# Linear attention with a ternary layer: denominators moved between two halves of a value projection, block-diagonal state, rounding on ScalarE, masks in two parts

### What does this kernel compute?

```python
xn = layernorm(x)
q, k, v = xn @ Wq.T, xn @ Wk.T, xn @ Wv.T          # split into 16 heads
phi_q, phi_k = elu(q) + 1, elu(k) + 1
kv = einsum('bhncd,bhnce->bhnde', phi_k, v)         # one state per chunk
S_prev, Z_prev = cumulated kv and phi_k.sum of the chunks before
A = where(tril, phi_q @ phi_k.T, 0)                 # within a chunk
num = A @ v + phi_q @ S_prev
den = A.sum(-1) + phi_q @ Z_prev + 1e-6
attn = (num / den) @ Wp.T + bp
xh = xn @ Hadamard512
scale = max(abs(xh)) / 7                            # per token
xq = clip(round(xh / scale), -8, 7) * scale
ffn = xq @ ternary(weight).T
out = x + attn + ffn
```

### Which lines change?

The denominators stand between two halves of the second value projection, and this projection ahead of the Hadamard products of tiles 2 and 3. The state is kept as block-diagonal tile: the key-value product writes into the diagonal blocks of a PSUM tile cleared once, and VectorE adds 256 columns instead of 128; GpSimd's `block_state` goes away. ScalarE multiplies and rounds in place of VectorE. The masks are two instructions of 1024 columns each in place of four of 512. On VectorE the first quantisation moves ahead of the butterflies of tiles 2 and 3, and the variance of the next layer norm behind the first masks. On GpSimd the second key addition moves ahead of the last butterflies.

```diff
 # GpSimd
-                block_state(0)
                 key_low(0)
 ...
                 keys_by_token(0)
+                keys_by_token(1)
                 for t in range(TILES):
                     last_butterfly(i, t)
+                keys_by_token(2)
                 if not last:
                     layer_norm_rstd(i + 1)
-                keys_by_token(1)
-                block_state(1)
-                keys_by_token(2)
+                keys_by_token(3)
                 y_low(0)
 ...
 # ScalarE
                 def round_off(j):
+                    act.wait_ge(u_small, 3 * (TILES * i + j + 1))
+                    act.activation(u_round[:, j, :], u_round[:, j, :], ACT.Copy, scale=u_inv[:, j:j + 1],
+                                   bias=ROUND).then_inc(u_ready, 1)
                     act.wait_ge(u_ready, TILES * i + j + 1)
 ...
+                values(1)
                 hadamard_odd(2)
                 hadamard_odd(3)
-                values(1)
                 move_residual()
 ...
 # VectorE, quantise and the order of the step
-                    dve.tensor_scalar(u_round[:, t, :], u_round[:, t, :], u_inv[:, t:t + 1], ROUND,
-                                      ALU.mult, ALU.add).then_inc(u_ready, 1)
 ...
                 dve.reciprocal(den[:], den[:]).then_inc(inv_ready, 1)
+                quantise(0)
                 butterfly(2)
 ...
                 butterfly(3)
-                if not last:
-                    layer_norm_variance(i + 1)
-                quantise(0)
 ...
+                def mask_scores(j):
+                    dve.wait_ge(a_full, TILES * i + j + 1)
+                    wait(dve, y_full, TILES * i + j)
+                    for b in range(2):
+                        dve.tensor_tensor(a_sb[:, 2 * b:2 * b + 2, :].rearrange("p m (h n) -> p h m n", h=HPB),
+                                          ps_r[:, :, 2 * b * CHUNK:2 * (b + 1) * CHUNK].rearrange("p h (m n) -> p h m n", m=2),
+                                          causal[:, :].unsqueeze(1).unsqueeze(1).broadcast_to([P, HPB, 2, CHUNK]),
+                                          ALU.mult).then_inc(a_ready, 1)
 ...
-                    dve.tensor_tensor(s_sum[:], ps_kv.rearrange("p (c n) -> p c n", c=KC),
-                                      s_sum[:], ALU.add).then_inc(s_ready, 1)
+                    dve.tensor_tensor(s_diag[:, (j + 1) % 2, :], ps_kv, s_diag[:, j % 2, :], ALU.add).then_inc(s_ready, 1)
 ...
-                for m in range(KC):
-                    mask_scores(0, m)
+                mask_scores(0)
+                if not last:
+                    layer_norm_variance(i + 1)
                 add_state(0)
                 quantise(1)
                 divide(0)
 ...
 # TensorE
                 project_v(0)
+                values_part(1, range(0, 2))
                 denominators()
+                values_part(1, range(2, KC)).then_inc(v_full, 1)
                 hadamard(2)
                 hadamard(3)
-                project_v(1)
 ...
 # key_values
-                            mm = pe.matmul(ps_kv[h * HEAD_DIM:(h + 1) * HEAD_DIM, m * HEAD_DIM:(m + 1) * HEAD_DIM],
+                            to = m * PAIR + h % 2 * HEAD_DIM
+                            mm = pe.matmul(ps_kv[h * HEAD_DIM:(h + 1) * HEAD_DIM, to:to + HEAD_DIM],
                                            k_tok[:, j, hc], v_tok[:, j, hc],
```

More of the change, by code:

```diff
@@ L72, in layer_kernel @@
         causal = sb("causal", [P, P], F32)
-        pair_block = sb("pair_block", [P, PAIR], F32)
         signs = sb("signs", [P, P], F32)
@@ L122, in layer_kernel @@
         a_sb = sb("a_sb", [P, KC, HPB * CHUNK], F32)
-        s_sum = sb("s_sum", [P, KC, HEAD_DIM], F32)
         s_diag = sb("s_diag", [P, 2, KC * PAIR], F32)
@@ L166, in layer_kernel @@
         ps_t, ps_o = bank("ps_t"), bank("ps_o")
-        ps_kv = ps_t[:, E // 2:E // 2 + KC * HEAD_DIM]
+        ps_kv = ps_t[:, 0:KC * PAIR]
         ps_p = [ps_r[:, h, :] for h in range(HPB)]
@@ L170, in layer_kernel @@
         ps_w = [ps_y[0], ps_y[1], ps_o[:], ps_t[:]]
-        ps_v, ps_u = [ps_p[2], ps_p[3], ps_o[:], ps_o[:]], [ps_o, ps_p[0], ps_o, ps_t]
+        ps_v, ps_u = [ps_p[2], ps_p[3], ps_o[:], ps_o[:]], [ps_o[:], ps_p[0], ps_o[:], ps_y[0]]
         def pairs(ps):
-            return ps[:, :].rearrange("p (a b n) -> p a b n", b=2, n=P)
+            return ps.rearrange("p (a b n) -> p a b n", b=2, n=P)
         w_loaded = [sem(f"w_loaded{i}") for i in range(5)]
@@ L219, in layer_kernel @@
         s_ready = sem("s_ready")
-        sdiag_ready = sem("sdiag_ready")
+        kv_clear = sem("kv_clear")
         den_full = sem("den_full")
@@ L344, in _ @@
             pool.memset(ones[:], 1.0).then_inc(const_pool, 1)
-            pool.memset(pair_block[:], 0.0).then_inc(const_pool, 1)
             pool.memset(den_sel[:], 0.0).then_inc(sel_ready, 1)
@@ L348, in _ @@
             pool.memset(carry_on[:], 1.0).then_inc(const_pool, 1)
-            pool.wait_ge(const_pool, 4)
+            pool.wait_ge(const_pool, 3)
             pool.memset(carry_on[:, 0:groups:per_batch], 0.0).then_inc(const_pool, 1)
@@ L352, in _ @@
                 rows = slice(h * HEAD_DIM, (h + 1) * HEAD_DIM)
-                pool.wait_ge(const_pool, 5 + h)
-                pool.memset(pair_block[rows, h % 2 * HEAD_DIM:(h % 2 + 1) * HEAD_DIM], 1.0).then_inc(const_pool, 1)
                 pool.wait_ge(sel_ready, 1 + h)
@@ L358, in _ @@
                             1.0).then_inc(sel_ready, 1)
-            pool.wait_ge(const_pool, 5 + HPB)
+            pool.wait_ge(const_pool, 4)
             pool.wait_ge(sel_ready, 1 + HPB)
@@ L437, in keys_by_token @@
                     pool.tensor_tensor(k_tok[:, j, :], kt_hi[:, j, :], kt_lo[:, j, :], ALU.add).then_inc(ktok_ready, 1)
[L439 to L447, removed]
                 def scale_ffn(j):
@@ L468, in step @@
                 keys_by_token(0)
+                keys_by_token(1)
                 for t in range(TILES):
                     last_butterfly(i, t)
+                keys_by_token(2)
                 if not last:
                     layer_norm_rstd(i + 1)
-                keys_by_token(1)
-                block_state(1)
-                keys_by_token(2)
+                keys_by_token(3)
                 y_low(0)
-                block_state(2)
                 scale_ffn(0)
-                keys_by_token(3)
                 y_low(1)
-                block_state(3)
                 scale_ffn(1)
@@ L643, in _ @@
         def _(dve):
-            dve.memset(s_sum[:], 0.0).then_inc(const_dve, 1)
+            dve.memset(s_diag[:], 0.0).then_inc(const_dve, 1)
             def layer_norm_stats(i, t):
@@ L723, in _ @@
                     dve.tensor_scalar(f_half[:, 1, :], f_scale[:], -0.5, None, ALU.mult).then_inc(f_done, 1)
-                    dve.wait_ge(const_pool, 7 + HPB)
+                    dve.wait_ge(const_pool, 6)
                     for c in range(KC):
@@ L731, in step @@
                 wait(dve, s_ready, 5 * i)
-                dve.tensor_scalar(s_sum[:], s_sum[:], carry_on[:, bass.ds(i, 1)], None, ALU.mult).then_inc(s_ready, 1)
+                dve.tensor_scalar(s_diag[:, 0, :], s_diag[:, 0, :], carry_on[:, bass.ds(i, 1)], None, ALU.mult).then_inc(s_ready, 1)
                 source = z_carry if first else z_last
@@ L784, in quantise @@
                     dve.reciprocal(u_inv[:, t:t + 1], u_max[:, t:t + 1]).then_inc(u_small, 1)
-                    dve.wait_ge(u_small, 3 * at + 3)
-                    dve.tensor_scalar(u_round[:, t, :], u_round[:, t, :], u_inv[:, t:t + 1], ROUND,
-                                      ALU.mult, ALU.add).then_inc(u_ready, 1)
                 butterfly(0)
@@ L798, in step @@
                 butterfly(3)
-                if not last:
-                    layer_norm_variance(i + 1)
-                quantise(0)
[L803 to L810, removed]
+                if first:
+                    dve.wait_ge(ternt_done, KC)
+                    dve.memset(ps_kv, 0.0).then_inc(kv_clear, 1)
+                def mask_scores(j):
[6 more added lines that the diff above has]
+                                          ALU.mult).then_inc(a_ready, 1)
                 def divide(j):
@@ L826, in add_state @@
                     dve.wait_ge(kv_full, TILES * i + j + 1)
-                    dve.wait_ge(sdiag_ready, TILES * i + j + 1)
                     dve.wait_ge(s_ready, 5 * i + j + 1)
-                    dve.tensor_tensor(s_sum[:], ps_kv.rearrange("p (c n) -> p c n", c=KC),
-                                      s_sum[:], ALU.add).then_inc(s_ready, 1)
+                    dve.tensor_tensor(s_diag[:, (j + 1) % 2, :], ps_kv, s_diag[:, j % 2, :], ALU.add).then_inc(s_ready, 1)
                 def next_low(t):
@@ L840, in step @@
                 divide(0)
-                for m in range(KC):
-                    mask_scores(1, m)
+                mask_scores(1)
                 add_state(1)
@@ L848, in step @@
                 divide(1)
-                for m in range(KC):
```

(35 more changed lines are left out.)

### What did one profiled run look like?

How to read it: one execution, slowest core, us unless ns; L and a number is a source line. 1 busy time by engine, 2 the same in 40 slices (tenths; PEclk the granted TensorE clock), 3 DMA queues, 4 the chain that set the end, 5 groups by cost and what they waited for, 6 DMA issues and landing times.

```text
span 2073.8 us, 62097 instructions
## 1 busy us (share of the span) xinstructions
PE 1977.8 (95%) x24146; PEld 1059.6 (51%) x24146; DVE 1760.1 (85%) x2890; ACT 1123.2 (54%) x1879; POOL 1449.3 (70%) x1257
## 2 busy tenths in 40 slices
PE   4999999999999999999999999999999999999998
PEld 3554555555555555555545555455555555555454
DVE  7888888988888988889888889888888888898885
ACT  4565545655555655555655456555556555556552
POOL 5677676767766776766776767677667767667765
PEclk9999999999999999999999999999999999999999
DMA  4544434433424433334334244334344333343332
GB/s 148 91 98 96 95 67 96 104 94 87 103 59 112 99 97 89 82 82 109 95 96 97 67 97 104 94 87 101 61 112 99 97 89 80 83 109 94 95 77 54
DMA packets 399754, 191.63 MB, mean 92 GB/s; under 512 B 355952, under 2 KB 356080, under 8 KB 399728
## 3 DMA queue, kind: packets, MB, share of 16 engines
q1 hardware_dynamic: 399728, 191.27, 39.0%
HBM read 72.68 MB, written 34.60 MB: 52 GB/s over the span
## 4 chain that ended last, share of the span: by engine, by line
PE 72%; DVE 17%; issue 6%; ACT 1%; POOL 1%; DMA 0%; DVEq 0%; POOLq 0%; ACTq 0%; SPq 0%
PE ps_o L904 25%; PE ps_r L904 20%; PE ps_r L1017 7%; PE ps_y L1055 6%; DVE phi_q L741 6%; PE ps_o L923 6%; PE ps_y L1027 4%; DVE z_cum L750 3%; DVE z_cum L761 3%; DVE stats L649 3%; PE ps_t L1043 2%; PE ps_y L958 2%; DVE phi_k L741 1%; ACT phi_e L557 1%; PE ps_t L904 1%
## 5 line engine op out<-in xcount | busy, mean ns | idle before, releaser
L552 ACT ACTIVATE phi_e<-ps_r,g_neg 128x512 f32<-128x512 f32 x256 | 176.0, 687 | 308.0 <-PE ps_r L904 305.9
L807 DVE TENSOR_TENSOR a_sb<-ps_r,causal 128x512 f32<-128x512 f32 x512 | 317.4, 681 | 17.8 <-PE ps_r L1017 14.8
L453 POOL TENSOR_TENSOR ffn<-ffn,ws_row 128x512 f32<-128x512 f32 x128 | 186.2, 1455 | 176.7 <-ACT ffn L531 176.7
L750 DVE TENSOR_TENSOR_SCAN z_cum<-phi_k,z_carry 128x512 f32<-128x512 f32 x128 | 270.8, 2116 | 8.1 <-DVE phi_k L741 0.6
L437 POOL TENSOR_TENSOR k_tok<-kt_hi,kt_lo 128x512 f32<-128x512 f16 x128 | 148.0, 1157 | 158.2 <-DMA kt_lo<-k_lo 158.2
L531 ACT ACTIVATE ffn<-ps_o,u_max 128x512 f32<-128x512 f32 x128 | 88.1, 688 | 303.8 <-PE ps_o L923 299.4
L431 POOL TENSOR_TENSOR k_lo<-phi_k,k_hi 128x512 f16<-128x512 f32 x128 | 231.5, 1828 | 0.6 <-ACT k_hi L540 0.6
L389 POOL TENSOR_TENSOR u_round<-u_pair 128x256 f32<-128x256 f32 x256 | 177.1, 730 | 66.0 <-DVE u_pair L771 66.0
L398 POOL TENSOR_TENSOR o_sb<-both,xb 128x512 f32<-128x512 f32 x128 | 206.4, 1613 | 12.9 <-DVE both L663 12.9
L458 POOL TENSOR_TENSOR y_lo<-y_sb,y_hi 128x512 f16<-128x512 f32 x128 | 148.2, 1158 | 93.3 <-ACT y_hi L595 93.3
L554 ACT ACTIVATE phi_z<-ps_r,phi_scale,g_qk 128x512 f32<-128x512 f32 x256 | 197.5, 771 | 0.0
(11 more groups left out here) (188 smaller groups left out, 4585.4 us busy)
## 6 DMA issues: line engine op xcount, KB each, us to landing
x_in<-in_L_attn_x_dram SPq DMA_DIRECT2D x32, 1024.0 KB, 5.5
z_cum<-den_rows SPq DMA_DIRECT2D x128, 256.0 KB, 4.6
out_dram<-o_sb SPq DMA_DIRECT2D x32, 1024.0 KB, 4.6
xt_hi<-xh SPq DMA_TRANSPOSE x128, 2.4
xt_lo<-xl SPq DMA_TRANSPOSE x128, 2.4
kt_hi<-k_hi SPq DMA_TRANSPOSE x128, 3.1
kt_lo<-k_lo SPq DMA_TRANSPOSE x128, 2.5
qt<-q SPq DMA_TRANSPOSE x128, 2.4
```

What stands on the lines that cost most here:

```text
L453: pool.tensor_tensor(ffn[:, j % 2, :], ffn[:, j % 2, :], ws_row[:], ALU.mult).then_inc(ffn_ready, 1)
L552: act.activation(phi_e[:, m % 2, :], ps_p[m % 2], ACT.Relu, scale=g_neg[:, w:w + 1]).then_inc(parts, 1)
L750: dve.tensor_tensor_scan(z_cum[:, m, :], phi_k[:, m, :], phi_k[:, m, :], z_carry[:, m:m + 1], ALU.add, ALU.bypass).then_inc(z_ready, 1)
L807: dve.tensor_tensor(a_sb[:, m, :].rearrange("p (h n) -> p h n", h=HPB), ps_r[:, :, m * CHUNK:(m + 1) * CHUNK], causal[:, :].unsqueeze(1).b ...
```

### How fast was the old version?

| | |
|---|---|
| time, median of 3 (lowest to highest) | 2076.74 us (2075.81 to 2076.95) |
| the profiled execution: time, span | 2075.52 us, 2073.8 us |
| granted TensorE clock, mean | 0.998 of full speed |
| busy: PE, DVE, POOL, ACT | 95%, 85%, 70%, 54% of the span |
| chain that ended last | PE 72%, DVE 17%, issue 6% |
| POOL block state (L443), x128 | 134.2 us busy, 1048 ns each |
| DVE product before the denominators (L761), in one group | 0.69 us; 1.44 us for the one that ran beside a GpSimd subtraction |
| DVE layer-norm variance of the next group, in one group | from 1021.95 to 1022.71 us |

### What was predicted before the run?

TensorE, busy 95% of the span, was taken to bound the kernel. A loss of 1.6 us in 31 groups, 50 us, on top of the time before gave 2126 us, range 2088 to 2148 us; chance of slower 0.78.

### What happened to the run time?

| | before | after |
|---|---|---|
| time, median of 4 runs (lowest to highest) | 2076.84 us (2075.81 to 2077.61) | 2143.74 us (2141.45 to 2145.34) |
| span of the profiled execution | 2073.8 us | 2142.0 us |
| busy: PE, DVE, POOL, ACT | 1977.8, 1760.1, 1449.3, 1123.2 us | 1979.3, 1746.8, 1296.1, 1197.8 us |

What follows compares the result with a forecast made beforehand.

Steps and rivals of the forecast that it cites:

- Both old gaps: TensorE's two waits per middle group, before denominators and first scores; closing both returns at most 1.75 us per group, 56 us.
- The one ahead of the scores: TensorE's wait of 0.73 us for ScalarE's copy of the second value tile, to be filled by the Hadamard products.
- The one ahead of the denominators: TensorE's wait of 1.02 us for VectorE's last product, to be filled by half of the second value projection.
- something that may happen: GpSimd's second key addition may hold up VectorE's last product, 1.44 us against 0.69 alone, making the loss about 2 us.
- The layer norm decides: The next group's layer norm comes later, delays ScalarE's fourth value copy, and the group ends 1.3 us later.
- The step that failed: On VectorE the variance, behind the first masks, ends near 1026.1 instead of 1022.7; first normalised tile near 1027.7 instead of 1025.54.
- The other terms: 1.60 us from GpSimd's power to ScalarE's first normalised tile, and 6.8 us from that tile to the fourth value copy.
- The strongest other way: The variance comes early enough for ScalarE to hide it; both gaps close, nothing opens: 2021 us; chance of faster 0.16.
- The rounding on ScalarE: One more rounding of some 0.7 us in ScalarE's queue between the first normalised tile and the fourth value copy.

### Why the prediction came out as it did

The forecast was 2126 us, slower by 50 us; the kernel took 2143.74 us, slower by 66.9 us. The direction and the queue that costs were foreseen; what makes the layer norm late was not, and that the size came near is in part luck.

**The main cause.** The kernel became slower because ScalarE's copies of the third and fourth value tile stand in its queue behind the next group's layer norm, and the change makes this layer norm come 3.18 us later in the group (first normalised tile, measured from the group's first Hadamard product). TensorE waits for these copies 51.5 and 44.5 us over the run, where it had no such wait. With these copies moved ahead in ScalarE's queue, along with a following cast and drain, and nothing else changed, the waits were gone and the kernel took 2044.39 us, 99.4 us less and 1.6% faster than the kernel before.

**Both old gaps can close.** The prediction gave 1.75 us in each group for them. The one ahead of the scores did close (23.5 us to none). The one ahead of the denominators went from 32.3 to 24.4 us only: GpSimd's second key addition, now directly behind the first, held up VectorE's last product (1.44 in place of 0.69 us). The prediction had this as something that may happen; the two additions take 2.71 us in all but the first of the 32 groups, and the wait comes 31 times. With this addition put back as well as the copies first, the wait was gone and the kernel took 2033.13 us. The trace agrees with the Trainium skill's page "SBUF — State Buffer", section "Who interferes with whom": a VectorE instruction with two SBUF inputs contends with a GpSimd instruction that reads SBUF; the product took 0.69 us with one such addition less, and 1.44 us with it.

**The layer norm decides.** Right as a mechanism, down to which two copies are late. The prediction let TensorE wait at the first ternary product alone, for the fourth copy; the larger wait, 51.5 us, is at the projection of the fourth value tile, for the third copy. Two more things were off.

The step that failed is the one that put the delay on VectorE alone ("Its variance moves on VectorE behind the first masks"). With the variance alone put back ahead of the masks the kernel still took 2136.06 us, and the first normalised tile came 0.23 us sooner, of 3.18. GpSimd was as late: its power started some 3.3 us later in the group than before. Of these, 1.94 us are its last butterflies, which end 12.83 us behind the group's first Hadamard product in place of 10.89; 1.16 us are the third key addition, now ahead of the power; and only 0.18 us are the wait for the variance. The last butterflies are late because TensorE makes the Hadamard products of tiles 2 and 3 behind the second value projection, which the prediction did not follow through to GpSimd: with this order alone put into the kernel before, the butterflies ended 1.16 us later, and so did the first normalised tile. Nearly all of the other 0.8 us goes with VectorE's product that the second key addition holds up: in the kernel with the copies first and this addition put back the butterflies ended at 12.10 us. With the variance and the power on GpSimd both put back the kernel took 2101.64 us, and the tile still came 1.86 us later than before. VectorE's way (variance done at 1063.56 us) and GpSimd's (key addition done at 1063.46 us) ended 0.10 us apart, so that by the trace either would have made the layer norm late without the other. Nothing in the prediction says that they should be equally long: that a sum over VectorE alone came near is luck.

The size was off too. The first masks were put 1.5 us sooner than before and came 0.78 us sooner (10.54 us behind the group's first Hadamard product in place of 11.32), since the second key addition held up VectorE's product ahead of them; with this addition put back and the copies first they came 1.51 us sooner, as forecast. From the end of the masks (1062.41) to that of the variance were 1.15 us, not 0.8: an instruction on four columns took 0.66 us. So the first normalised tile came 3.18 us later where 2.2 were expected, and the first ternary product 2.19 us where the estimate was 1.3 us, 2 with the key addition, and 1.6 taken. The key addition, counted at less than half, is thus most of what the forecast lacked. The other terms held: 1.51 us from the power to the first normalised tile (1063.63 to 1065.14 us; 1.60 expected), and 6.52 us from there to the start of the fourth copy (6.8).

**The strongest other way.** With both gaps closed and nothing opened, 2021 us were named. No run reached it; nearest came the kernel with the copies first and the second key addition back, at 2033.13 us, with 10.1 us of waits for the fourth copy left.

**The rounding on ScalarE.** It counted as 0.7 us in the queue. With the rounding put back on VectorE the kernel took 2132.42 us: the wait of the ternary product fell from 44.5 to 21.1 us, 0.75 us in each group, and the other did not fall.

### What carries over to other kernels?

When a result is made later on one engine, look at what stands behind its consumer in the consumer's queue: in the changed kernel a normalised tile at 1000.00 us, which TensorE used from 1025.34 us on, held up two short copies that TensorE needed at once. Put work that frees a PSUM bank ahead of work that waits for a late input, and only then close gaps on the busy engine. Before a delay is put on one engine, check whether a second one arrives at the same time: here undoing the one on VectorE alone gave back 7.7 of 66.9 us. And when products change places on TensorE, follow what becomes of their results on every engine: here two Hadamard products that came 2.36 us later in the group delayed GpSimd's last butterflies, and with them the layer norm.

### What did the runs show of the hardware?

Instructions of VectorE with almost no work can be long beside GpSimd. `mean_neg`, a `tensor_scalar` on 128x4, took 0.16 us in every group of the changed kernel. With the copies first and the second key addition moved behind the butterflies, where it runs beside two such additions, it took 1.20 us in ten of the 32 groups and 0.16 us in the others; in the kernel before it took 0.77 us in 23 groups and 0.16 us in nine. VectorE and GpSimd in one of the ten groups:

```profile
1010.62 1.20 DVE L640 TENSOR_SCALAR mean_neg<-mv 128x4 f32<-128x4 f32 x1
```

```profile
1009.52 2.27 POOL L432 TENSOR_TENSOR k_tok<-kt_hi,kt_lo 128x512 f32<-128x512 f16 x2
```

It ends at 1011.82 us, 0.03 us after the additions. One group can so mislead: the group of the kernel before that was read for the prediction is one of the nine.

GpSimd can be held up in its turn. Of the two additions beside VectorE's products on 512 columns in the changed kernel the first took 1.15 us and the second 1.60 us, 2.71 us together; the two behind the butterflies, shown above, took 2.27 us.
